# A graph attention layer: edge and one-hot products merged over 64-node windows, and gathers held to three groups ahead of TensorE

### What is the reference?

```python
h, q, k, v = (node_features @ W + b for W, b in ((Wn, bn), (Wq, bq), (Wk, bk), (Wv, bv)))
eh = edge_features @ We + be
attn_in = concatenate([q[src], k[tgt], eh], axis=-1)
hmid = leaky_relu(attn_in @ A1 + b1, 0.2)
scores = leaky_relu(hmid @ A2 + b2, 0.2)
w = softmax(scores.mean(axis=-1), axis=0)          # over all edges
out = segment_sum(w[:, None] * v[tgt], src)
y = layernorm(h + out) * gamma + beta
x = layernorm(x + y)
```

### Which lines change?

The destination products are kept in float32 and stored to DRAM (`pk_dram`). For every pair the 64 rows of its window are loaded beside the 64 rows of edge weights into one 128-row weight, and the one-hot of the destinations, in float32, stands above the edge features in one moving tile, so that a group takes one float32 product in place of one float32 and three bfloat16 products. TensorE's loop counts in the value that its semaphores take, and reads one word each 8 pairs. The rows ring has 16 slots, and Pool waits until the third group back has been added. Scores are turned every 16 groups. The steps that read the windows' places, in the last four chunks of the table stage before, stand in the middle of it.

```diff
+LAG = 3
+AHEAD = 4
+SHOWN = 2
+PRE = 4
...
+            of_part = blocks // PK_PARTS
+            for k in range(PK_PARTS):
+                sp.wait_ge(s_pk, chunks // PK_PARTS * (k + 1))
+                sp.dma_start(pk_dram[k * of_part * P:(k + 1) * of_part * P, :].rearrange("(b p) d -> p b d", p=P),
+                             pk_blocks[:, k * of_part:(k + 1) * of_part, :]).then_inc(s_pk_out, 16)
...
+            sp.wait_ge(s_window_e, 1)
+            sp.wait_ge(s_pk_out, 16 * PK_PARTS)
+
+            def pair_load(p, slot):
+
+                at = word(sp, base, p, n_pad - WINDOW)
+                sp.dma_start(window_w[0:WINDOW, slot, :], pk_dram[bass.ds(at, WINDOW), :]).then_inc(s_pair[slot], 16)
                 sp.dma_start(dst_b[:, slot, :],
-                             dst_pairs[bass.ds(q, 1), :].to_broadcast([P, PAIR])).then_inc(s_dst[slot], 16)
-                wait(sp, s_edge_used, q - 1)
-                sp.dma_start(edge[:, slot, :], edges[bass.ds(q, 1), :, :].rearrange("a p n -> (a p) n")).then_inc(
-                    s_edge[slot], 16)
+                             dst_pairs[bass.ds(p, 1), :].to_broadcast([WINDOW, PAIR])).then_inc(s_pair[slot], 16)
+                sp.dma_start(moving[WINDOW:P, 2 * slot:2 * slot + 2, :].rearrange("p s n -> p (s n)"),
+                             edges[bass.ds(p, 1), :, :].rearrange("a p n -> (a p) n")).then_inc(s_pair[slot], 16)
...
-            for c in range(chunks):
-                pool.wait_ge(s_pk_mid, c + 1)
-                pool.tensor_tensor(pk[:, c * CHUNK:(c + 1) * CHUNK, 2, :],
-                                   pk_rest[:, c % WIDE, :].rearrange("p (j d) -> p j d", j=CHUNK),
-                                   pk[:, c * CHUNK:(c + 1) * CHUNK, 1, :], ALU.subtract).then_inc(s_pk_lo, 1)
...
-            def turn(i, w, later):
+            def turn(i, w, later, of=RING):
                 pool.wait_ge(s_src[w], 16 * (i // SRC_RING + 1) if isinstance(i, int) else later)
-                for r in range(RING):
+                for r in range(of):
                     if not isinstance(i, int) or i > 0:
-                        pool.wait_ge(s_added, FIRST + RING * i + r - RING + 1)
+                        pool.wait_ge(s_added, RING * i + r - LAG + 1)
                         pool.sem_inc(s_passed, 1)
                     for k in range(TILES):
                         at = r * TILES + k
                         gather(rows[:, r, k, :], src_i[:, w, at:at + 1], s_rows[r])
...
+            turn(turns, turns % SRC_RING, None, 2 * LAST_PAIRS)
...
-            def table_step(c):
+            act.dma_start(b2_cols[:, 0:1], b2_tiled.rearrange("(p a) -> p a", a=1)).then_inc(s_weights, 16)
+
+
+            for c in range(chunks):
                 act.wait_ge(s_table, c + 1)
-                act.copy(pk[:, c * CHUNK:(c + 1) * CHUNK, 0, :], wide[c % WIDE][:, :, 1, :]).then_inc(s_pk_hi, 1)
-                if c > 0:
-                    middle(c - 1)
-
-            for c in range(chunks):
-                table_step(c)
-            middle(chunks - 1)
+                act.copy(pk_blocks[:, c * CHUNK:(c + 1) * CHUNK, :], wide[c % WIDE][:, :, 1, :]).then_inc(s_pk, 1)
...
+            def heads_of_pair(u, tick, last_pair=False):
+
+                pe.wait_ge(s_hidden[u], tick)
+                if u == 0:
+                    pe.wait_ge(s_head_l, tick)
+                for h in range(2):
+                    g = 2 * u + h
+                    ends = g == RING - 1 or (last_pair and h == 1)
+                    last = pe.matmul(heads, a2_wide[:, g, :], hidden[:, 2 * (u % 2) + h, :], start=(g == 0), stop=ends,
+                                     skip_group_check=True)
+                    if ends:
+                        last.then_inc(s_heads, 1)
+
+            def heads_turn(tick):
+
+                pe.wait_ge(s_head_l, tick)
+                pe.wait_ge(s_score, tick)
                 for k in range(TILES):
                     last = pe.transpose(turned[:, k * P:(k + 1) * P], head_l[:, k * P:(k + 1) * P], ident[:, :])
                 last.then_inc(s_head_t, 1)
 
-            def add_rows(q, h, slot, u, i):
-
-                g = 2 * q + h
-                if isinstance(q, int) and q < FIRST_PAIRS:
-                    pe.wait_ge(s_rows_0[g], 64)
-                    four = [rows_0[:, g, k, :] for k in range(TILES)]
-                else:
-                    pe.wait_ge(s_rows[2 * u + h], 64 * (i + 1))
-                    four = [rows[:, 2 * u + h, k, :] for k in range(TILES)]
-                for k in range(TILES):
-                    last = pe.matmul(pre[2 * slot + h][:, k * P:(k + 1) * P], four[k], ident[:, :], is_transpose=True,
-                                     start=False, stop=(k == TILES - 1), skip_group_check=True)
-                last.then_inc(s_added, 1)
-
-            def pair_step(q, slot, turn, u, i):
+            def pair_step(u, tick):
+
+                first, slot = 2 * (u % 2), u % AHEAD
+                if u == 0:
+                    more[0] = word(pe, more_i, tick >> TICK_BITS, windows)
+                pe.wait_ge(s_onehot[u], tick)
                 for h in range(2):
-                    g = 2 * q + h
-                    to = pre[2 * slot + h]
-                    if h == 0:
-                        pe.wait_ge(s_edge[slot], 16 * (turn + 1))
-                    wait(pe, s_hidden, g - QUAD + 1)
-                    product = pe.matmul(to, w_fold[:, 2 + h, :], edge[:, slot, :], start=True, stop=False,
-                                        skip_group_check=True)
-                    if h == 1:
-                        product.then_inc(s_edge_used, 1)
-                    else:
-                        word = word_of(pe, g)
-                    first, more = window_of(word, h)
-                    pe.wait_ge(s_onehot, g + 1)
-                    for c in range(3):
-                        last = pe.matmul(to, flat[:, bass.ds(first * (3 * P) + c * P, P)], onehot[:, h, :],
-                                         start=False, stop=False, skip_group_check=True)
-                    last.then_inc(s_onehot_used, 1)
-                    with pe.If(more > 0):
-                        n_extra, n_before = rounds_of(pe, g)
-                        with pe.Fori(0, n_extra) as r:
-                            pe.wait_ge(s_extra, n_before + r + 1)
-                            done = (first + r * EXTRA).with_bounds(min_val=0, max_val=blocks - 1)
-                            for w in range(EXTRA):
-                                for c in range(3):
-                                    at = done * (3 * P) + (1 + w) * 3 * P + c * P
-                                    last = pe.matmul(to, flat[:, bass.ds(at, P)], extra[:, w, :],
-                                                     start=False, stop=False, skip_group_check=True)
+                    pe.matmul(pre[first + h], window_w[:, slot, :], moving[:, 2 * slot + h, :], start=True, stop=False,
+                              skip_group_check=True)
+                with pe.If(more[0] > 0):
+                    q = (tick >> TICK_BITS - 3) + (u - TURN_PAIRS)
+                    n = word(pe, rounds_i, q, windows)
+                    with pe.If(n > 0):
+                        done = word(pe, before_i, q, pairs * windows)
+                        with pe.Fori(0, n) as r:
+                            pe.wait_ge(s_extra_w, 16 * done + 16 * r + 16)
+                            pe.wait_ge(s_extra, done + r + 1)
+                            for h in range(2):
+                                last = pe.matmul(pre[first + h], extra_w[:, :], extra[:, h * GROUP:(h + 1) * GROUP],
+                                                 start=False, stop=False, skip_group_check=True)
                             last.then_inc(s_extra_used, 1)
-                    add_rows(q, h, slot, u, i)
-
-                    if h == 1:
-                        score_mm(2 * q, 2 * slot, quad_of(q, u, i), quad_slot(q, u, 0))
-                        if slot == 1 and (not isinstance(q, int) or q > 1):
-                            heads_turn(quad_of(q, u, i) - 1)
-                    elif not isinstance(q, int) or q > 0:
-                        back = 1 - slot
-                        score_mm(2 * q - 1, 2 * (1 - slot) + 1, quad_of(q, u, i) - back, quad_slot(q, u, back))
-
-            def node_step(i, u):
-                if u == 0 and valid(i):
-                    if isinstance(i, int) and i == 0:
+                for h in range(2):
+                    pe.wait_ge(s_rows[2 * u + h], tick)
+                    for k in range(TILES):
+                        last = pe.matmul(pre[first + h][:, k * P:(k + 1) * P], rows[:, 2 * u + h, k, :], ident[:, :],
+                                         is_transpose=True, start=False, stop=(k == TILES - 1), skip_group_check=True)
+                    last.then_inc(s_added, 1)
+                if u > 0:
+                    heads_of_pair(u - 1, tick)
+                elif not isinstance(tick, int) or tick > TICK:
```

(196 more changed lines are left out.)

438 lines of the change are left out of this document (195 added, 243 removed).

### What did one profiled run look like?

One profiled execution on the slowest core, in us unless ns is written; L12 is line 12 of the kernel. 1 busy time (PEld: TensorE's weight loads), 2 busy tenths in 40 slices (PEclk: granted clock), 3 DMA queues, 4 the chain that ended last, 5 costly groups with the idle time before them and its releaser, 6 DMA issues.

```text
span 4158.9 us, 58569 instructions
## 1 busy us (share of the span) xinstructions
PE 3012.5 (72%) x10415; PEld 1465.4 (35%) x10416; DVE 1411.5 (34%) x3449; ACT 750.2 (18%) x1268; POOL 3094.6 (74%) x3270
## 2 busy tenths in 40 slices
PE   6777767777777777777777777777777777777775
PEld 4333333333333333333333333333333333333332
DVE  5343444443444344344432222222222222222223
ACT  3111111111111111111111111111111111111111
POOL 5777777777777777777777777777777777777775
PEclk8898998888899889998989898899898888888887
DMA  6444444444444444444433333333333333333432
GB/s 185 115 118 120 116 122 116 117 117 120 116 122 116 117 121 116 122 116 120 118 110 108 104 104 108 103 104 108 104 107 103 104 108 103 105 107 103 109 103 61
DMA packets 311865, 467.39 MB, mean 112 GB/s; under 512 B 88001, under 2 KB 153665, under 8 KB 311698
## 3 DMA queue, kind: packets, MB, share of 16 engines
q1 hardware_dynamic: 207138, 254.92, 21.3%
q0 software_dynamic: 103328, 211.82, 19.5%
q10 hardware_dynamic: 1360, 0.20, 0.0%
HBM read 446.78 MB, written 19.86 MB: 112 GB/s over the span
## 4 chain that ended last, share of the span: by engine, by line
POOL 69%; issue 23%; DMA 3%; PE 3%; POOLq 1%; DVE 1%; ACT 0%; SPq 0%; DVEq 0%
POOL rows L500 69%; DMA rows<-pq_dram,src_i 3%; PE banks L713 1%; PE banks L692 1%; PE banks L724 1%; POOLq L514 1%; PE banks L658 0%; POOLq L515 0%; PE banks L733 0%; DVE spans L821 0%; PE banks L700 0%; DVE rows L815 0%; DMA xa<-in_x_chunks_dram 0%; DVE pk_rest L811 0%; POOL pk L495 0%
## 5 line engine op out<-in xcount | busy, mean ns | idle before, releaser
L500 POOL DMA_INDIRECT rows<-pq_dram,src_i x3200 | 3031.9, 947 | 975.3 <-issue 963.1
L926 DVE SCALAR_TENSOR_TENSOR hidden<-banks,bias_col,sloped 128x512 f32<-128x512 f32 x806 | 605.2, 751 | 2435.1 <-ACT sloped L612 1362.4
L713 PE MATMUL banks<-ident,rows 128*128 128x128 f32 x3224 | 573.8, 306 | 1062.8 <-DMA rows<-pq_dram,src_i 1057.0
L612 ACT ACTIVATE sloped<-banks,bias_col 128x512 f32<-128x512 f32 x806 | 553.7, 687 | 3298.3 <-PE banks L713 3277.1
L692 PE MATMUL banks<-hidden,a_wide 128*128 128x512 f32 x1612 | 980.2, 695 | 0.7 <-DVE hidden L926 0.7
L724 PE MATMUL banks<-edge,w_fold 128*128 128x512 f32 x1612 | 956.2, 679 | 19.4 <-DMA edge<-in_edges_dram 19.4
L713 PEld LDWEIGHTS banks<-ident,rows 128*128 128x128 f32 x3224 | 400.9, 154 | 1393.8 <-DMA rows<-pq_dram,src_i 1324.8
L733 PE MATMUL banks<-onehot,pk 128*128 128x512 bf16 x2418 | 702.7, 402 | 0.0
L733 PEld LDWEIGHTS banks<-onehot,pk 128*128 x2418 | 254.6, 105 | 663.2 <-issue 580.6
L724 PEld LDWEIGHTS banks<-edge,w_fold 128*128 128x128 f32 x1612 | 339.6, 222 | 378.0 <-issue 358.2
L909 DVE TENSOR_SCALAR onehot<-dst_b,iota_f 128x512 bf16<-128x512 uint16 x806 | 296.5, 368 | 9.2 <-DMA dst_b<-in_dst_pairs_dram 8.3
(11 more groups left out here) (133 smaller groups left out, 623.4 us busy)
## 6 DMA issues: line engine op xcount, KB each, us to landing
dst_b<-in_dst_pairs_dram SPq DMA_DIRECT2D x403, 256.0 KB, 3.8
edge<-in_edges_dram SPq DMA_DIRECT2D x403, 256.0 KB
rows<-pq_dram,src_i POOLq DMA_INDIRECT x3200
xa<-in_x_chunks_dram SPq DMA_DIRECT2D x25, 256.0 KB, 3.2
pq_dram<-rows SPq DMA_DIRECT2D x25, 256.0 KB, 2.5
node_x<-in_x_blocks_dram SPq DMA_DIRECT2D x100, 64.0 KB
node_r<-in_x_rows_dram SPq DMA_DIRECT2D x100, 64.0 KB
y_dram<-node_y SPq DMA_DIRECT2D x100, 64.0 KB
```

The source lines that it names most:

```text
L500: pool.indirect_dma_start(to, None, pq_dram, bass.IndirectOffsetOnAxis(at, 0)).then_inc(s, 16)
L612: act.activation(sloped[:, h, :], pre[2 * slot + h], ACT.Identity, bias=bias_col[:, 1:2], scale=SLOPE).then_inc(s_sloped, 1)
L713: last = pe.matmul(pre[2 * slot + h][:, k * P:(k + 1) * P], four[k], ident[:, :], is_transpose=True, start=False, stop=(k == TILES - 1), s ...
L926: dve.scalar_tensor_tensor(out=hidden[:, j, :], in0=pre[j], scalar=bias_col[:, 0:1], in1=sloped[:, h, :], op0=ALU.add, op1=ALU.max).then_i ...
```

### What were the times without the change?

| What | Value |
| --- | --- |
| median of 3 runs | 4161.09 us |
| the profiled execution's own time | 4160.77 us |
| its span in the profile | 4158.9 us |
| Pool busy | 3094.6 us (74%) |
| TensorE busy (its weight loads apart) | 3012.5 us (72%) |
| VectorE busy | 1411.5 us (34%) |
| ScalarE busy | 750.2 us (18%) |
| chain that ended last | POOL 69%, issue 23%, DMA 3%, PE 3% |

### What happened to the run time?

Run time went up by 2.1%.

The changed kernel takes 4250.5 us in the median of 8 runs (4246.8 to 4251.9), against 4161.61 us (8 runs) before: a ratio of 1.0213, with a 95% interval of 1.0202 to 1.0224. It is slower by 2.1%. The profiled execution has a span of 4249.9 us, 91.0 us more than the 4158.9 us of before.

A forecast was written before the change was run, and what follows sets the result against it. Pool's 3224 back-to-back indirect gathers were taken to bound the kernel. First add 104 + gather groups 4021 + tail 42 + span-to-timing gap 2 = 4169 us, plus 2 for rare stalls: 4171 us, range 4156 to 4192.

The forecast's parts named there:

- TensorE's savings: TensorE's loop: the merged product and the loop without register work save time only on an engine that waits for rows.
- 803 groups x 5.008: Pool's gathers after the opening: 803 groups of four at 5.008 us each, as before, 4021 us in all.
- the two ends: Before and after the steady gathers: apart from Pool's new wait, the only places where the time could move.
- Pool stands 20 us at the start: Loop start: Pool stops at its fourth group near 84 us and waits 20 us for the first add near 104.
- The prediction's other case: Loop start: the store overlaps the table stage, first group added by 84 us, no stall; about 4149 us in all.
- Start and tail: Both ends of the run: first gather at about 69 us from a lighter table stage; tail stays 42 us.

### Why was the prediction wrong?

The prediction was 4171 us with a range up to 4192, for an outcome of 4250.5 us.

- **Pool, which issues the gathers of the source rows, bounds the kernel, and TensorE's savings lie off the path: right.** TensorE's busy time fell from 3012.5 to 2686.2 us and the program from 58,569 to 35,923 instructions, and the idle time between gathers stayed at 0.305 us.
- **The step that failed: "803 groups x 5.008", four gathers a group in 5.008 us, as before.** The prediction held that only the two ends and the brake can move the time, and so put the effect of VectorE's new operation on the gathers at nothing. They went from 1.252 to 1.280 us each, 89.4 us in all. The main cause of the slowdown is VectorE's merged one-hot. The separate one-hots of before were 512 columns of bfloat16, a group each, in 0.37 us in the mean, and the gathers stood only 11 us above their median of 0.944 us in the whole run. The merged product wants it in float32 above the edge features of the pair, in one operation of 64 x 1024 in 0.74 us, and a gather that comes 0.12 us into its work while this runs stands until it ends. Now the gathers stand 101 us above their median, 97 of it under this operation. With the one-hot written by ScalarE and all else as changed the kernel took 4150.54 us, and with VectorE's form that also sums its output 4148.44 us, where the kernel before took 4158.92 us in the same comparison: the whole loss goes with that operation. Written as two halves of 0.47 us, it took 4191.36 us.
- **The timing made it larger.** In the trace of the changed kernel 263 of the 403 one-hots start 0.9 to 1.2 us after the start of a gather, so that the next gather, 1.25 us after it, runs into them; evenly spread it would be a quarter. The one-hot follows the leaky relu, that follows the transposes, and those follow the landing of a gather, so it tends to return at the same place of Pool's beat; no run shifted it alone.
- **Pool stands 20 us at the start because of the brake, the wait for the third group back: wrong.** The code issues the first 16 groups without any wait; TensorE added the first group only near 113 us (the prediction said 104), 38 us after the first gather, and Pool did not stop. Nor did it later: with the brake set back to 16 groups the kernel took 4250.31 us. The prediction's other case, about 4149 us with no stall, is near what the kernel takes once the hold-up is gone (4150.54 and 4148.44 us), but partly by luck, as start and tail were longer there than assumed and the gathers a little faster.
- **Start and tail: mis-sized.** The first gather came at 74.83 us where 69 was predicted (79.48 before), and the tail took 48.5 us where 42 was.

The Trainium skill, page "SBUF — State Buffer", section "Who interferes with whom", says that VectorE and GpSimd share one pair of SBUF ports as an exclusive lock, which VectorE takes for the whole of an operation that runs in a two-port mode or that reads two SBUF tensors beside a GpSimd operation that reads SBUF, and not otherwise; a `tensor_scalar` that also writes out its accumulator is not among those that enter such a mode. By that rule a plain `tensor_scalar` that runs in such a mode holds gathers up; what it costs is from the runs. They agree: the plain one-hot (0.74 us) and the one with two inputs (1.27 us) hold gathers up, the summing form (1.26 us) and the leaky relu with an input in PSUM (0.75 us) do not, apart from 39 gathers, 4 us in all, with a leaky relu over them and a one-hot right behind it. That the plain one-hot runs in a two-port mode is inferred, from its 0.74 us beside the 1.26 us of the summing form; that the gather counts as one that reads SBUF, from its row in the profile, which names the table of row numbers (`src_i`) as its input. No run changed only where the leaky relu's input lies.

### What carries over to other kernels?

Where Pool issues indirect DMAs back to back and sets the pace, a VectorE operation beside it can be on the critical path, however idle VectorE is (30% busy here). Look at those between SBUF tiles: what a gather loses is the rest of the operation at one moment near the gather's start, so here one operation of 0.74 us cost more (the gathers took 101 us above their median) than two of 0.47 us (37 us). Another form that takes longer (1.26 us) or another engine can be the faster kernel.

### What did the runs show of the hardware that was not expected?

- A gather of 128 rows is open to such a delay at one moment, 0.12 us after its start. An operation that starts earlier and is still running then makes the gather longer by the rest of it: by up to 0.53 us with the merged one-hot of 0.74 us, and by up to 1.06 us with an operation of 1.27 us.
- Who comes first goes first, and the gather's own hold is short: 49 merged one-hots started less than 0.075 us ahead of a gather, and none of these gathers took more than 0.003 us over its median, while the one-hots took up to 0.79 us where their median is 0.74.
- A start after that moment isn't always free: 39 gathers with a leaky relu over the moment and a merged one-hot that followed 0.13 to 0.42 us into the gather took up to 0.33 us longer, until some 0.04 us after the one-hot's start. With the one-hot in two halves or with two inputs nearly all such starts cost nothing; why is open.
- The form of an operation decides, not its length: 1024 columns from uint16 to float32 took 0.74 us plainly, 1.26 us with the sum of the row and 1.27 us with a second input; only the middle one left the gathers at 0.944 us in the mean.
- ScalarE's operations of 1.148 us between SBUF tiles, two for each pair, held no gather up: the gathers took 947 ns in the mean, as before the change, and 947 ns in the median.
